# Row scores from the high parts alone, two heads in opposite halves of the rows; query weights in two transfers; the first half of the down projection ahead of the shared expert

## The diff under test

Four things change. The highs of a unit's second head are written to partitions 64 to 127 of `qa` and its lows to 0 to 63; GpSimd's copies into `qb` (always partitions 0 to 63) are then two for each batch, with a wait between. `row_scores` multiplies the highs alone: each head's matmul has 64 rows, the first head's rows 0 to 63, the second's 64 to 127, and it waits for highs instead of lows. The query weights come in two transfers, 256 columns and 768, the second issued once the second half of the context has landed. In the down projection, the first two of four products come ahead of the shared expert's.

```diff
--- before.py
+++ after.py
@@ -142,7 +142,8 @@
         outt = sb("outt", [P, DIM])
 
         ld_c = [sem("ld_c0"), sem("ld_c1")]
-        ld_x, ld_p, ld_q, ld_f = sem("ld_x"), sem("ld_p"), sem("ld_q"), sem("ld_f")
+        ld_q = [sem("ld_q0"), sem("ld_q1")]
+        ld_x, ld_p, ld_f = sem("ld_x"), sem("ld_p"), sem("ld_f")
         ld_o, ld_g, ld_d = sem("ld_o"), sem("ld_g"), sem("ld_d")
         warm_set = sem("warm_set")
         var_ready, std_ready = sem("var_ready"), sem("std_ready")
@@ -155,6 +156,7 @@
         rstd_ready = sem("rstd_ready")
         nmr_ready = sem("nmr_ready")
         q_done, qh_ready, ql_ready, qb_ready = sem("q_done"), sem("qh_ready"), sem("ql_ready"), sem("qb_ready")
+        qb_even = sem("qb_even")
         m_done, mx_ready = sem("m_done"), sem("mx_ready")
         crow_done, crow_ready = sem("crow_done"), sem("crow_ready")
         s_done, p_done = sem("s_done"), sem("p_done")
@@ -195,9 +197,13 @@
             for half in range(2):
                 ts = slice(half * CT, (half + 1) * CT)
                 sp.dma_start(cs[:, ts, :], c_t[:, ts, :]).then_inc(ld_c[half], 16)
-            sp.dma_start(wq[:, :], wq_d).then_inc(ld_q, 16)
-
-            sp.wait_ge(ld_q, 16)
+            q0 = 2 * P
+            sp.dma_start(wq[:, 0:q0], wq_d[:, 0:q0]).then_inc(ld_q[0], 16)
+
+            sp.wait_ge(ld_c[1], 16)
+            sp.dma_start(wq[:, q0:], wq_d[:, q0:]).then_inc(ld_q[1], 16)
+
+            sp.wait_ge(ld_q[1], 16)
             sp.dma_start(wf1[:, :], wf1_d).then_inc(ld_f, 16)
             sp.dma_start(wof2[:, :, :], wof2_d.rearrange("p (k d) -> p k d", d=DIM)).then_inc(ld_o, 16)
             sp.dma_start(wgus[:, :], wgus_d).then_inc(ld_g, 16)
@@ -230,9 +236,15 @@
             nc.gpsimd.tensor_scalar(centre[:, :], ident[:, :], 1.0, 1.0 / DIM, ALU.mult, ALU.subtract).then_inc(centre_set, 1)
             nc.gpsimd.memset(mhalf[:, :], -0.5).then_inc(mhalf_set, 1)
             nc.gpsimd.memset(minus[:, :], -1.0).then_inc(mhalf_set, 1)
+            pool.wait_ge(consts, 9)
+            pool.wait_ge(centre_set, 1)
+            pool.wait_ge(mhalf_set, 2)
             for i, (a, b) in enumerate(QBATCH):
                 pool.wait_ge(qh_ready, i + 1)
-                nc.gpsimd.tensor_copy(qb[0:DH, 2 * a:2 * b, :], qa[0:DH, 2 * a:2 * b, :]).then_inc(qb_ready, 1)
+                nc.gpsimd.tensor_copy(qb[0:DH, 2 * a:2 * b:2, :], qa[0:DH, 2 * a:2 * b:2, :]).then_inc(qb_even, 1)
+                pool.wait_ge(qb_even, i + 1)
+                nc.gpsimd.tensor_copy(qb[0:DH, 2 * a + 1:2 * b:2, :], qa[DH:P, 2 * a + 1:2 * b:2, :]).then_inc(qb_ready, 1)
+                pool.wait_ge(qb_ready, i + 1)
 
             for n in range(SPLIT):
                 if n not in DVE_LOWS:
@@ -270,8 +282,10 @@
             def project_queries(i):
                 a, b = QBATCH[i]
                 if i == 0:
-                    pe.wait_ge(ld_q, 16)
+                    pe.wait_ge(ld_q[0], 16)
                     pe.wait_ge(xnT_ready, 1)
+                elif i == 1:
+                    pe.wait_ge(ld_q[1], 16)
                 elif i == 2:
                     pe.wait_ge(kb_ready, 1)
                 for u in range(a, b):
@@ -286,11 +300,12 @@
 
             def row_scores(u):
 
-                pe.wait_ge(ql_ready, batch_of(u) + 1)
+                pe.wait_ge(qh_ready, batch_of(u) + 1)
                 if u >= 1:
                     pe.wait_ge(mx_ready, u)
                 for h in range(2):
-                    last = mm(bM[:, h, :], qa[:, 2 * u + h, :], ka[:, :])
+                    own = slice(h * DH, (h + 1) * DH)
+                    last = mm(bM[:, h, :], qa[own, 2 * u + h, :], ka[own, :])
                 last.then_inc(m_done, 1)
 
             def rows_of_maxima(u):
@@ -307,6 +322,8 @@
 
                 u, j = n // 2, n % 2
                 hs = slice(2 * u, 2 * u + 2)
+                if j == 0:
+                    pe.wait_ge(ql_ready, batch_of(u) + 1)
                 if n == 4:
                     pe.wait_ge(ql_ready, len(QBATCH))
                 elif n >= 2:
@@ -495,13 +512,13 @@
             pe.wait_ge(sel_ready, 1)
             mm(b_sel[:, 0:P], sel[:, 0:P], ident[:, :]).then_inc(sel_done, 1)
             pe.wait_ge(ld_d, 32)
-            for p in range(EP):
-                if p == 0:
+            for half in range(2):
+                pe.wait_ge(hc_ready, half + 1)
+                for p in range(half * PAIRS, (half + 1) * PAIRS):
+                    last = mm(b_d[:, 0:DIM], hcT[:, p, :], wd[:, p, :], start=(p == 0), stop=(p == EP - 1))
+                if half == 0:
                     pe.wait_ge(hs_ready, 1)
                     mm(b_so[:, 0:DIM], hsT[:, :], wds[:, :]).then_inc(so_done, 1)
-                if p % 2 == 0:
-                    pe.wait_ge(hc_ready, p // 2 + 1)
-                last = mm(b_d[:, 0:DIM], hcT[:, p, :], wd[:, p, :], start=(p == 0), stop=(p == EP - 1))
             last.then_inc(d_done, 1)
 
         @block.scalar
@@ -514,7 +531,8 @@
                 act.wait_ge(q_done, i + 1)
                 o = bQ[i][:, 0:(b - a) * P].rearrange("p (u q) -> p u q", q=P)
                 for h in range(2):
-                    last = nc.scalar.activation(qa[0:DH, 2 * a + h:2 * b:2, :], o[h * DH:(h + 1) * DH, :, :], ACT.Copy)
+                    own = slice(h * DH, (h + 1) * DH)
+                    last = nc.scalar.activation(qa[own, 2 * a + h:2 * b:2, :], o[own, :, :], ACT.Copy)
                 last.then_inc(qh_ready, 1)
 
             def row_of_maxima(u):
@@ -685,7 +703,8 @@
                 o = bQ[i][:, 0:(b - a) * P].rearrange("p (u q) -> p u q", q=P)
                 for h in range(2):
                     hs = slice(2 * a + h, 2 * b, 2)
-                    last = nc.vector.tensor_tensor(qa[DH:P, hs, :], o[h * DH:(h + 1) * DH, :, :], qa[0:DH, hs, :], ALU.subtract)
+                    own, other = slice(h * DH, (h + 1) * DH), slice((1 - h) * DH, (2 - h) * DH)
+                    last = nc.vector.tensor_tensor(qa[other, hs, :], o[own, :, :], qa[own, hs, :], ALU.subtract)
                 last.then_inc(ql_ready, 1)
 
             def maxima(u):
```

## The computation

```python
# x: (4, 256, 128), context: (4, 512, 128), 16 heads of 64, one K and V for all heads
q = (layer_norm(x) @ Wq).reshape(b, n, 16, 64).transpose(0, 2, 1, 3) * 64 ** -0.5
k, v = split(layer_norm(context) @ Wkv)          # 64 + 64 columns
attn = softmax(einsum('bhid,bjd->bhij', q, k))
out = einsum('bhij,bjd->bhid', attn, v) -> (b, n, 1024) @ Wo
h, gate = split(xn @ Wff1); out = out + silu(gate) * h @ Wff2
x = x + tanh(g_xattn) * out

z = layer_norm(x).reshape(-1, 128)               # then a mixture of 8 experts, the best 4 used
routed = sum over experts of cw[e] * (silu(z @ Wg[e]) * (z @ Wu[e])) @ Wd[e]
shared = (silu(z @ Wg_s) * (z @ Wu_s)) @ Wd_s
x = x + tanh(g_ffn) * (routed + shared)
```

## Where the time went without the edit

| what | value |
|---|---|
| median of 3 runs (lowest to highest) | 50.41 us (50.08 to 50.44) |
| the profiled execution's own time | 50.15 us |
| its span, slowest core (all cores) | 48.0 us (47.5 to 48.0) |
| TensorE busy | 42.3 us, 88% |
| ScalarE, VectorE, GpSimd busy | 33.5, 32.7, 22.7 us |
| chain that ended last, by engine | TensorE 42%, ScalarE 24%, VectorE 13%, DMA 9% |
| issue to landing: query weights (512 KB), context half (128 KB) | 5.9 us, 3.4 us (median of two) |

### Profiler output for the unedited kernel

One profiled execution on the slowest core, in us unless ns is written; L12 is line 12 of the kernel. 1 busy time (PEld: TensorE's weight loads), 2 busy tenths in 40 slices (PEclk: granted clock), 3 DMA queues, 4 the chain that ended last, 5 costly groups with the idle time before them and its releaser, 6 DMA issues.

```text
span 48.0 us, 1172 instructions; the slowest of 8 cores (47.5 to 48.0 us)
## 1 busy us (share of the span) xinstructions
PE 42.3 (88%) x421; PEld 31.1 (65%) x421; DVE 32.7 (68%) x87; ACT 33.5 (70%) x76; POOL 22.7 (47%) x39
## 2 busy tenths in 40 slices
PE   2999988999979999957999999999999999983900
PEld 0333227889449776917787878999999668942800
DVE  2125494499699999899797979797321287889420
ACT  0664078699999999996999999979594254990000
POOL 4770000130157979799699999970800024027000
PEclk9999999999999999999999999999999999999996
DMA  0498740399979820000000000000000000000001
GB/s 0 94 228 80 208 188 0 58 317 312 250 183 313 316 82 14 0 0 0 0 0 0 0 20 0 7 0 14 0 0 0 0 0 0 0 0 0 0 0 55
DMA packets 1525, 3.29 MB, mean 68 GB/s; under 512 B 176, under 2 KB 880, under 8 KB 1520
## 3 DMA queue, kind: packets, MB, share of 16 engines
q1 hardware_dynamic: 1232, 3.05, 22.7%
q10 hardware_dynamic: 288, 0.17, 2.2%
HBM read 3.16 MB, written 0.07 MB: 67 GB/s over the span
## 4 chain that ended last, share of the span: by engine, by line
PE 42%; ACT 24%; DVE 13%; DMA 9%; issue 4%; POOL 3%; SPq 1%; DVEq 0%; POOLq 0%; ACTq 0%
PE ps L263 17%; DMA cs<-in_ctx 9%; PE ps L325 6%; ACT p L534 5%; PE ps L317 4%; ACT ph L536 4%; ACT qa L517 4%; PE ps L362 3%; PE ps L364 3%; PE ps L360 3%; ACT L570 3%; ACT qb L522 2%; PE ps L376 2%; PE ps L357 2%; ACT zc L558 2%
## 5 line engine op out<-in xcount | busy, mean ns | idle before, releaser
L242 POOL TENSOR_TENSOR pl<-p,ph 128x512 f16<-128x512 f32 x14 | 16.0, 1157 | 3.4 <-ACT ph L536 2.9
L694 DVE TENSOR_REDUCE mx<-ps 128x2 f16<-128x1024 f32 x8 | 9.8, 1225 | 0.7 <-PE ps L263 0.5
L534 ACT ACTIVATE p<-ps 128x512 f32<-128x512 f32 x16 | 9.6, 602 | 0.1
L536 ACT ACTIVATE ph<-ps 128x512 f16<-128x512 f32 x15 | 9.1, 606 | 0.0
L325 PE MATMUL ps<-qb,kb 65*128 65x256 f16 x32 | 6.1, 271 | 1.1 <-DVE qb L698 0.8
L235 POOL COPY qb<-qa 64x768 f16<-64x768 f16 (+1 forms) x3 | 2.2, 749 | 9.7 <-ACT qa L517 9.7
L263 PE MATMUL ps<-warm 128*16 128x512 f16 x14 | 5.9, 606 | 0.9 <-POOL warm L214 0.9
L362 PE MATMUL ps<-vm,ph 128*128 128x64 f16 x60 | 6.3, 195 | 0.0
L360 PE MATMUL ps<-vm,ph 128*128 128x65 f16 x60 | 6.3, 193 | 0.0
L364 PE MATMUL ps<-vm,pl 128*128 128x65 f16 x60 | 6.3, 192 | 0.0
L317 PE MATMUL ps<-qa,ka 128*128 128x256 f16 x32 | 6.1, 272 | 0.0
(11 more groups left out here) (127 smaller groups left out, 84.4 us busy)
## 6 DMA issues: line engine op xcount, KB each, us to landing
wof<-in_wof SPq DMA_DIRECT2D x1, 768.0 KB, 8.0
wgus<-in_wgus SPq DMA_DIRECT2D x1, 580.0 KB, 9.0
wq<-in_wq SPq DMA_DIRECT2D x1, 512.0 KB, 5.9
wf<-in_wf SPq DMA_DIRECT2D x1, 512.0 KB, 4.8
cs<-in_ctx SPq DMA_DIRECT2D x2, 128.0 KB, 3.4
wd<-in_wd SPq DMA_DIRECT2D x1, 256.0 KB, 8.4
pars<-in_par ACTq DMA_DIRECT2D x1, 103.0 KB, 4.5
xs<-in_x ACTq DMA_DIRECT2D x1, 64.0 KB, 2.8
```

The lines of the kernel that those rows point to most:

```text
L242: nc.gpsimd.tensor_tensor(pl[:, n % PSLOTS, :], p32[:, n % PSLOTS, :], ph[:, n % PSLOTS, :], ALU.subtract).then_inc(pl_ready, 1)
L534: last = nc.scalar.activation(p32[:, n % PSLOTS, :], bank_of(n), ACT.Exp, scale=SM_SCALE)
L536: last = nc.scalar.activation(ph[:, n % PSLOTS, :], bank_of(n), ACT.Exp, scale=SM_SCALE)
L694: nc.vector.tensor_reduce(mx[:, hs], bM, AX_X, ALU.max).then_inc(mx_ready, 1)
```

## On the chip

The kernel now needs 1.2% less time.

The changed kernel took 49.72 us (49.38 to 49.98) against 50.32 us: 0.988 of the time before, 95% interval 0.9844 to 0.9916. Timed again on another chip it was 0.9848 (0.9801 to 0.9895). The prediction said 49.5 us. Some executions of every kernel are disturbed (the slowest of the changed one took 65.21 us, at a granted clock near 0.6), and every ratio here leaves out executions in which one half of the cores runs at a lower clock, or that lie over 1.5% above the fastest of their kernel.

What follows compares the result with a forecast made beforehand. Three engines bound the kernel in turn, ScalarE from 9.7 to 20 us and TensorE from 21.9 to 38.1 us among the stretches. Savings of 0.55 + 0.25 + 0.1 = 0.9 us gave 49.5 us, range 48.9 to 50.2.

Steps and rivals of the forecast that it cites:

- The middle: TensorE bounds 21.9 to 38.1 us without idle time; two row scores side by side save 0.18 us, three times, 0.55 us.
- GpSimd has room for the longer query copies: Lows lie about 1 us ahead of use; copies lengthen their start by perhaps 0.3 us, absorbed by idle time.
- The down projection gives 0.25 us: In the tail, two products run from about 43.9 us, the shared follows, the last two start at about 44.6: 0.25 us less.
- The start gives 0.1 us: The context's second half heads the chain at 4.28 us; fewer query weights compete with it, maybe 0.1 us.
- The way to slower: 64-row scores do not overlap and late second weights cost over 1 us on the ScalarE stretch: 51.1 us; chance slower 0.05.
- the feed-forward weights start 1.2 us later: At the start, feed forward weights start about 1.2 us later but have over a microsecond before use.

Runs made afterwards that it cites:

- the scores alone: The kernel before with the 64-row scores, turned `qa` halves, GpSimd's six copies and their waits; transfers and down projection as before: 1.0056 (1.0017 to 1.0096).

## Afterwards

### Why the prediction was right in its time and wrong in its largest steps

The prediction was 49.5 us (48.9 to 50.2) for a measured 49.72, made up of 0.55 us from the shorter row scores, 0.25 from the down projection and 0.1 from the transfers, 0.9 us in all for a measured 0.6. The time came out near that sum; its two large terms did not, and the largest term of the measured gain was in none of its sentences. That the time fell into the range is largely luck.

**The main cause.** The largest single part of the gain, 0.34 us of 0.60 (of 0.77 by the ratio measured on a second chip), comes from GpSimd's program having grown from 64 to 72 instructions. The kernel before with nothing but eight satisfied waits more on GpSimd (68 instructions) ran at 0.9933 (0.9913 to 0.9953), 0.34 us faster; its time exceeded its longest core span by 1.79 us instead of 2.12, as in the changed kernel (1.77). What changes with the length, on every core traced, is when GpSimd's last 8 KB of instructions are fetched: with 64 instructions 1.5 to 1.7 us behind the last instruction of the span, outside the span; with 68 or 72 it comes 3.3 to 4.9 us ahead of that instruction, under the tail. That the end of the execution waits for this fetch fits the traces of every kernel here, but the wait itself was not seen. The Trainium skill says on its page "Runtime: NRT & Kernel Launch", section "Instruction fetch mechanics", that a sequencer fetches its next block by its own DMA queue while it executes the current one, and that crossing a block is mostly hidden. The fetch under the tail agrees with the first; as to the second, 0.34 us of the time hung here on the length of one program, and the measurement decides.

**The middle: the stretch from 21.9 to 38.1 us is bound by TensorE, and the two row scores, side by side, save 0.18 us three times.** This was the largest term, 0.55 us, and it gave nothing on the slowest core (23.72 us before and after). The chain of waits did run on TensorE without idle time, and the two row scores did stream side by side (0.39 us for both instead of 0.59). But the time from the matmuls of the row of maxima to the next chunk went only from 0.54 to 0.53 us: entering and leaving the 64-row form cost about 0.1 us each, which took the 0.2 us back. With a constant in place of the row of maxima the same stretch took 0.63 us with 64-row scores and 0.65 with 128-row scores. The Trainium skill, "TensorEngine Tiling (Array Packing)", section "Tiling Modes", says that a change of the tiling mode drains TensorE and that different tiles run in parallel; this trace agrees with both (0.1 us more on entry and 0.1 us on leaving, 0.39 us for both). Nor would a saving have shown: the chunk's second part waited, before and after, 0.87 to 0.88 us from the matmuls of the row of maxima for VectorE's copy of that row. With the constant, and three subtractions on VectorE instead of one, the unit's period fell from 2.38 to 2.16 us, where ScalarE was busy 2.16 of 2.16 us. The step that failed is reading a chain full of matmuls as a TensorE without waits. Matmuls are pipelined there (a pair listed with 0.38 us has its successor 0.22 us behind it), so that their listed ends cover the pauses; the idle weight loader (0.20 us ahead of the second part) was the sign.

**What the scores did give** is a shorter wait, not less work. Before, four of eight cores took 23.91 to 23.95 us for the middle and the others 23.72 or 23.78; with the scores alone all took 23.71 or 23.72. On such a core the chain passes through VectorE's second reduction of maxima. It began 0.63 us behind its row scores (12.21 to 12.84), in the changed kernel 0.43 us (11.32 to 11.75), because both heads' scores are complete together. That it is this step which frees the 0.2 us was read from the traces, not isolated. It is worth 0.1 us in the mean, and it matters where the start is early: with the transfers alone every core took 23.92 us or more, which is part of why that kernel gained nothing.

**GpSimd has room for the longer query copies.** That was true of its subtractions (8.29 us for seven in both). But the prediction looked no further along GpSimd: its reciprocal in the tail came 0.35 us later than before. It started right after the shared expert's gate on ScalarE, whose result it does not use but the next instruction waits for. Why its place in the program matters stays open; with four instructions more it was on time, with eight more it was late.

**The down projection gives 0.25 us, as two products fit in ahead of the shared one.** Put into the kernel before alone, the new order costs 0.09 us (7.68 instead of 7.59 us on every core, 1.0028 of the time). The first product did start earlier, but by 0.11 us (a wait of 0.81 us instead of 0.92). The prediction then let the last two products start at about 44.6 us, right behind the second half; in fact the two products and the shared one ahead of them take 1.03 us (43.67 to 44.70 in the changed kernel). The shared product, 64 rows deep, now stands between products of 128 rows, and from the first start to the last the matmuls of the down projection take 1.46 us instead of 1.27. In the change the order pays all the same, as a cover: with the scores alone TensorE waited 1.25 us for the late shared rows, three of eight cores fell to a granted clock of 0.5 and needed up to 8.64 us for the tail; with the products ahead the wait was 0.81 us, and all cores took 7.68.

**The start gives 0.1 us, as fewer query weights compete with the context.** The mechanism held and was undersized: with the two transfers alone the context's second half came 0.6 us earlier in the mean. What stopped it was the 14 warm-up matmuls, 0.43 us apart while TensorE is at 1.2 GHz; on cores that stay there they hold the first transpose until 6.8 us. With ten, the first transpose came at 5.4 to 5.9 us on every core. Beside the other parts, the transfers moved the key copy from 9.28 to 8.94 us in the mean and the time from 0.9908 to 0.9848 of before, with intervals that overlap.

**The way to slower** (no overlap of the scores, weights landing too late) did not happen. There was overlap; the second weights had landed by 7.5 us, and their first use is at 10.48. Nor did the feed-forward weights start 1.2 us later: they were issued at 7.46 us, where it was 7.55 before.

The sum as measured: -0.34 us for the longer GpSimd program, about -0.2 for the start on the slowest core, -0.1 in the middle in the mean, +0.09 for the tail, -0.55 us for a measured -0.60. The terms come from different chips and executions and are good to about 0.1 us.

### What to carry to other kernels

Ask of every saving on a busy TensorE what the next matmul waits for: follow one period of the timeline with the weight loader's idle times in it, and measure from the start of one group to the start of the next rather than by durations. Run each part of a change alone and look at the time outside the span too; here three parts that gave 0.9989, 1.0056 and 1.0028 alone gave 0.985 to 0.988 together, because one repaired what another broke: with the scores alone, the 0.34 us from the longer program were lost again in the tail. Before crediting a small gain to an idea, pad the program with waits that are already met and time that.

### What the runs showed of the hardware that was not expected

- Four instructions more on GpSimd made the kernel 0.34 us faster; no engine's work changed. The last 8 KB of instructions came 3.3 to 3.6 us ahead of the last instruction instead of 1.5 to 1.7 us behind it.
- A group of 64-row matmuls between 128-row ones costs about 0.1 us on entry and 0.1 us on leaving, as much as running two 512-column matmuls side by side saves.
- A wait of 1.25 us on TensorE ahead of the down projection went with a fall of the granted clock to 0.5 on three of eight cores in one execution; after waits of 0.92 and 0.81 us none fell there in the executions profiled. The three were those whose clock had risen earliest.
- The warm-up matmuls stood 0.43 us apart for 512 columns, the 1.2 GHz level, while the profile's clock row read 0.9 or more; by the spacing the clock rose between about 3.5 and 7 us, at a different time on each core.
- With 10 warm-up matmuls instead of 14 the best two of ten executions were 0.9 us faster than before, and the worst 2.5 us slower.
